# Half-size products for three quarters of v, and DMA transposes for k, in a linear-attention block

## The diff under test

Passes 1 to 3 keep eight row groups of v (NVG = 8); the other 24 become six v quads (NVQ = 6) of seven products each, with the tokens as stationary operand and 128 columns of weights moving, 32 matmuls to a product. Their snapshots and evictions are on VectorE, with the bias put in; `x_sums` moves from row groups 8 to 23 to row groups 0 to 7, two at a time. P1 of the next v quad goes ahead of P4 and P3. The 16 copies of w_o go behind the loads of the first 16 quad chunks of pass 1. In passes 1 to 3, `scores` makes no transposes and ScalarE no `ktok` copies: the SyncE queue issues a DMA transpose per unit, into four `ktok` buffers, woven with the output transposes.

```diff
+NVQ = 6
+NVG = QK0 - 4 * NVQ
+NCV = NVG // 8
+NQA = NVQ + NQ
...
-                ktok = [sb(f"ktok{i}", [128, 512], BF16, cy) for i in range(2)]
+                ktok = [sb(f"ktok{i}", [128, 512], BF16, cy) for i in range(4)]
...
+            def transpose_k(p, n):
+
+                u, h, s = p * 32 + n, n // 2, n % 2
+                sync.wait_ge(s_kq, tile_place(p, h, s))
+                sync.wait_ge(s_kv, u - 3)
+                sync.dma_start_transpose(
+                    out=blocks(ktok[u % 4][:, :]),
+                    in_=kbuf(p, h)[:, s * 512:(s + 1) * 512]
+                    ).then_inc(s_ktd[u % 4], 16)
...
                     if p > 0 and i == QK0:
-                        for n in range(27):
-                            transpose_out(p * 32 + n, p, n // 2, n % 2)
+                        for qd in range(NQ):
+                            k0 = qd // 2 * 4
+                            z = 2 * (qd - 2)
+                            if z > 0:
+                                transpose_out(p * 32 + z - 1, p, (z - 1) // 2, 1)
+                            if qd % 2 == 1:
+                                transpose_k(p, k0)
+                            if z >= 0:
+                                transpose_out(p * 32 + z, p, z // 2, 0)
+                            if qd % 2 == 1:
+                                transpose_k(p, k0 + 1)
+                                transpose_k(p, k0 + 2)
+                                transpose_k(p, k0 + 3)
...
-                        if i == QK0:
-                            for qd in range(NQ):
-                                if qd + 1 < NQ:
-                                    weight_sums(p, qd + 1)
-                                load_chunk(c0 + 4 + qd + 3)
+                        if i == NVG:
+                            for a in range(NQA):
+                                if a + 1 < NQA:
+                                    weight_sums(p, a + 1)
+                                load_chunk(c0 + NCV + a + 3)
+                                if p == 1 and a < 16:
+                                    narrow_o(a)
...
-                    if p == 1 and i < QK0 and i % 2 == 0:
-                        gpsimd.wait_ge(s_mm, mm_group(p, i))
-                        narrow_o(i // 2)
...
-            def k_tokens(u):
-                scalar.wait_ge(s_kt, u + 1)
-                if u >= 2:
-                    scalar.wait_ge(s_kv, u - 1)
-                scalar.copy(ktok[u % 2][:, :], pxt[u % 2][:, 0:512]).then_inc(s_kft, 1)
...
+            def snapshot_v(p, a, k):
...
+                vector.wait_ge(s_mm, mm_product(p, a, slot))
+                vector.tensor_tensor(blocks(xy[k]), blocks(bank_of("x", p, a)[:, :]),
+                                     bias_v(p, a, (0, 1, 1)[k]), ALU.add
+                                     ).then_inc(s_vsnap, 1)
...
+            def quads_v(p):
+                snapshot_v(p, 0, 0)
+                for a in range(NVQ):
+                    evict_vq(p, a, 0)
+                    snapshot_v(p, a, 1)
+                    snapshot_v(p, a, 2)
+                    evict_vq(p, a, 1)
+                    if a + 1 < NVQ:
+                        snapshot_v(p, a + 1, 0)
+                    evict_vq(p, a, 2)
+                    evict_vq(p, a, 3)
...
-                    if p > 0 and 8 <= i < 24:
-                        x_sums(p, i - 8)
+                    if p > 0 and i < 8:
+                        x_sums(p, 2 * i)
+                        x_sums(p, 2 * i + 1)
+                    if p > 0 and i == NVG:
+                        quads_v(p)
...
+                if a < NVQ:
+                    for m in range(4):
+                        for k in range(8):
+                            last = tensor.matmul(
+                                bank[:, m * 128:(m + 1) * 128],
+                                tokens(k, m * 128, 128), weights(k),
+                                start=(fresh and m == 0 and k == 0), stop=(k == 7),
+                                skip_group_check=True)
...
+            def quads_v(p):
+                product(p, 0, P1)
+                for a in range(NVQ):
+                    product(p, a, P2)
+                    if a == 0:
+                        tensor.wait_ge(s_sx, p * 8)
+                    product(p, a, P6)
+                    product(p, a, P5)
+                    product(p, a, P7)
+                    product(p, a + 1, P1)
+                    product(p, a, P4)
+                    product(p, a, P3)
...
-                if u >= 2:
-                    tensor.wait_ge(s_st, u - 1)
-                for j in range(4):
-                    c0 = s * 512 + j * 128
-                    last = tensor.transpose(pxt[u % 2][:, j * 128:(j + 1) * 128],
-                                            k[:, c0:c0 + 128], identb[:, :])
-                last.then_inc(s_kt, 1)
+                if p == 0:
+                    if u >= 2:
+                        tensor.wait_ge(s_st, u - 1)
+                    for j in range(4):
+                        c0 = s * 512 + j * 128
+                        last = tensor.transpose(pxt[u % 2][:, j * 128:(j + 1) * 128],
+                                                k[:, c0:c0 + 128], identb[:, :])
+                    last.then_inc(s_kt, 1)
...
-                tensor.wait_ge(s_kft, u + 1)
+                if p == 0:
+                    tensor.wait_ge(s_kft, u + 1)
+                    tokens = ktok[u % 2]
+                else:
+                    tensor.wait_ge(s_ktd[u % 4], 16 * ((u - 32) // 4 + 1))
+                    tensor.wait_ge(s_st, u - 1)
+                    tokens = ktok[u % 4]
```

More of the change, by code:

```diff
@@ L94 @@
 SUM_OF = {P7: 1, P6: 2, P5: 3, P4: 4}
-NGW = QK0 + NQ * NS + NG - FO0
-NCW = 4 + NQ + 8
+NVQ = 6
+NVG = QK0 - 4 * NVQ
+NCV = NVG // 8
+NQA = NVQ + NQ
+NGW = NVG + NQA * NS + NG - FO0
+NCW = NCV + NQA + 8
 def mm_base(p):
@@ L104, in mm_group, with product_order, mm_product, ts_base @@
 def mm_group(p, i):
-    if p == 0 or i < QK0:
+    if p == 0 or i < NVG:
         return mm_base(p) + i + 1
-    return mm_base(p) + QK0 + NQ * NS + i - FO0 + 1
-def mm_product(p, qd, slot):
-    return mm_base(p) + QK0 + qd * NS + slot + 1
+    return mm_base(p) + NVG + NQA * NS + i - FO0 + 1
+def product_order():
+    turn = [(0, P1)]
+    for a in range(NVQ):
+        turn += [(a, slot) for slot in (P2, P6, P5, P7)]
+        turn += [(a + 1, P1), (a, P4), (a, P3)]
+    turn += [(NVQ, slot) for slot in range(1, NS)]
+    return turn + [(a, slot) for a in range(NVQ + 1, NQA) for slot in range(NS)]
+PRODUCT_AT = {what: at for at, what in enumerate(product_order())}
+def mm_product(p, a, slot):
+    return mm_base(p) + NVG + PRODUCT_AT[a, slot] + 1
+def ts_base(p, a):
+    return ((p - 1) * NQA + a) * 4
 def chunk_base(p):
@@ L126, in chunk_of @@
     p, ci = divmod(c - NCHUNK, NCW)
-    kind = "v" if ci < 4 else "quad" if ci < 4 + NQ else "fo"
-    return p + 1, kind, ci - {"v": 0, "quad": 4, "fo": 4 + NQ}[kind]
+    kind = "v" if ci < NCV else "quad" if ci < NCV + NQA else "fo"
+    return p + 1, kind, ci - {"v": 0, "quad": NCV, "fo": NCV + NQA}[kind]
 def chunk_done(c):
@@ L168, in banks_in_turn @@
         for i in range(NG):
-            if p > 0 and i == QK0:
-                for qd in range(NQ):
+            if p > 0 and i == NVG:
+                for a in range(NQA):
                     x, w, z = free
[L172 to L175, removed]
+                    take(("x", p, a), x)
+                    take(("w", p, a), w)
+                    take(("z5", p, a), z)
+                    take(("z3", p, a), z)
                     free[:] = [w, x, z]
-            if p > 0 and QK0 <= i < FO0:
+            if p > 0 and NVG <= i < FO0:
                 continue
@@ L243, in build_nc @@
     lnb_in = nc.dram_tensor("lnb", [128, NT], F32, kind="ExternalInput")
+    wvq_in = nc.dram_tensor("w_vq", [NVQ, 128, 4096], F32, kind="ExternalInput")
     identb_in = nc.dram_tensor("identb", [128, 128], BF16, kind="ExternalInput")
@@ L342, in build_nc @@
         s_ot = [sem(f"ot{i}") for i in range(4)]
+        s_ktd = [sem(f"ktd{i}") for i in range(4)]
         s_stg = [sem(f"stg{i}") for i in range(2)]
@@ L389, in build_nc @@
         s_snap = sem("snap")
+        s_vsnap = sem("vsnap")
         s_wo = sem("wo")
@@ L467, in transpose_x @@
                 if m == 0:
-                    sync.wait_ge(s_mm, mm_product(p - 1, NQ - 1, P3))
+                    sync.wait_ge(s_mm, mm_product(p - 1, NQA - 1, P3))
                 sync.wait_ge(s_xn, g + 1)
@@ L582, in load_chunk @@
                 if kind == "quad":
+                    src = wvq_in[n, :, :] if n < NVQ else wqk_in[n - NVQ, :, :]
                     for j in range(4):
@@ L612, in load_chunk, with weight_sums @@
                                      ).then_inc(s_w[sl][j], 16)
-            def weight_sums(p, qd):
-                c = chunk_base(p) + 4 + qd
-                n = ((p - 1) * NQ + qd) * 4
+            def weight_sums(p, a):
```

(157 more changed lines are left out.)

10 lines of the change are left out of this document (4 added, 6 removed).

## What the kernel has to compute

```
xn = layernorm(x)                                # x: 8 x 4096 x 2048
q, k, v = xn @ Wq + bq, xn @ Wk + bk, xn @ Wv + bv   # 16 heads of 128
qf, kf = elu(q) + 1, elu(k) + 1
# chunks of 128 tokens; state before a chunk: kv_ex, ksum_ex
out = (qf @ kv_ex + tril(qf @ kf.T) @ v) / (qf @ ksum_ex + row sums of tril + EPS)
s = out @ Wo + bo
g = silu((layernorm(x) * ln_w + ln_b) @ ternary(W))
y = x + s * g
```

## The kernel as it stood

| | |
|---|---|
| time, median of three runs | 2403.16 us (2403.0 to 2464.7) |
| profiled execution: time, span of its slowest core | 2395.68 us, 2394.1 us |
| TensorE busy | 2328.4 us, 97% |
| VectorE, ScalarE, GpSimd busy | 54%, 31%, 30% |
| chain that ended last | TensorE 89%, DMA 7%, VectorE 2% |
| HBM over the span | 189 GB/s |

### Profiler output for the unedited kernel

How to read it: one execution, slowest core, us unless ns; L and a number is a source line. 1 busy time by engine, 2 the same in 40 slices (tenths; PEclk the granted TensorE clock), 3 DMA queues, 4 the chain that set the end, 5 groups by cost and what they waited for, 6 DMA issues and landing times.

```text
span 2394.1 us, 40195 instructions; the slowest of 8 cores (2371.3 to 2394.1 us)
## 1 busy us (share of the span) xinstructions
PE 2328.4 (97%) x12746; PEld 1132.4 (47%) x12746; DVE 1302.6 (54%) x2675; ACT 750.6 (31%) x1337; POOL 715.1 (30%) x756
## 2 busy tenths in 40 slices
PE   5999999989999999999999999999999999999998
PEld 2445555434444455544444455554344445554443
DVE  5225777645633477755653267765554337675443
ACT  3135555224400355512310155542220035552000
POOL 0100000111112777511110477721111267761110
PEclk8999999999999999999999999999999999999999
DMA  8999677786789755557893356658897345554441
GB/s 202 196 225 197 148 177 164 189 215 200 189 144 129 126 89 91 131 174 218 228 206 68 60 87 91 90 141 244 189 215 157 55 71 96 91 125 141 150 154 71
DMA packets 211133, 355.10 MB, mean 148 GB/s; under 512 B 116720, under 2 KB 116720, under 8 KB 202736
## 3 DMA queue, kind: packets, MB, share of 16 engines
q0 software_dynamic: 72448, 209.75, 42.6%
q1 hardware_dynamic: 119040, 109.08, 18.3%
q10 hardware_dynamic: 19440, 33.69, 5.5%
HBM read 402.78 MB, written 50.33 MB: 189 GB/s over the span
## 4 chain that ended last, share of the span: by engine, by line
PE 89%; DMA 7%; DVE 2%; issue 1%; ACT 1%; ACTq 0%; DVEq 0%; POOL 0%; SPq 0%; POOLq 0%
PE pj L1332 48%; PE pj L1383 24%; PE pj L1349 9%; DMA y<-xys 2%; DMA xys<-x 2%; PE pa L1428 1%; PE px L1421 1%; DMA ring<-w_v 1%; PE px L1440 1%; PE po L1459 1%; PE po L1456 1%; DVE bst L942 1%; PE pj L1486 1%; DMA xln<-x 1%; DMA stg<-w_f 0%
## 5 line engine op out<-in xcount | busy, mean ns | idle before, releaser
L1332 PE MATMUL pj<-ring,big 128*128 128x512 bf16 x6144 | 1348.8, 381 | 22.3 <-DVE tf L1192 11.9
L1332 PEld LDWEIGHTS pj<-ring,big 128*128 128x128 f16 (+1 forms) x6144 | 600.5, 98 | 748.0 <-issue 45.7
L1383 PE MATMUL pj<-big,ring 128*128 128x512 f16 x2688 | 608.6, 379 | 9.1 <-ACT xys L728 5.1
L1383 PEld LDWEIGHTS pj<-big,ring 128*128 128x128 bf16 x2688 | 253.9, 98 | 292.6 <-issue 13.8
L974 DVE TENSOR_TENSOR big<-pj,brow 128x512 bf16<-128x512 f32 x128 | 88.5, 691 | 302.5 <-PE pj L1332 302.5
L728 ACT COPY xys<-pj 128x512 f32<-128x512 f32 x144 | 84.1, 584 | 479.1 <-PE pj L1383 479.1
L1349 PE MATMUL pj<-big,ring 128*128 128x512 f16 x1024 | 230.8, 379 | 0.0
L641 POOL DMA_DIRECT2D y<-xys x128 | 73.3, 574 | 415.7 <-DVE xys L1214 402.6
L1034 DVE SCALAR_TENSOR_TENSOR xys<-pj,lnr,xys 128x512 f32<-128x512 f32 x144 | 107.7, 748 | 146.9 <-ACT xys L728 112.5
L585 POOL DMA_DIRECT2D ring<-w_qk x192 | 104.1, 559 | 261.5 <-PE pj L1332 117.5
L1192 DVE SCALAR_TENSOR_TENSOR tf<-pj,r,c_b 128x512 f32<-128x512 f32 x128 | 94.8, 747 | 157.5 <-PE pj L1332 130.9
(11 more groups left out here) (119 smaller groups left out, 2081.6 us busy)
## 6 DMA issues: line engine op xcount, KB each, us to landing
ring<-w_qk POOLq DMA_DIRECT2D x192, 256.0 KB, 6.3
ring<-w_v POOLq DMA_DIRECT2D x64, 512.0 KB, 12.7
stg<-w_f SPq DMA_DIRECT2D x32, 1024.0 KB, 8.2
ring<-wscf POOLq DMA_DIRECT2D x64, 512.0 KB, 7.5
xys<-x ACTq DMA_DIRECT2D x128, 256.0 KB, 4.7
y<-xys POOLq DMA_DIRECT2D x128, 256.0 KB, 5.8
xln<-x SPq DMA_DIRECT2D x28, 1024.0 KB, 9.4
ring<-wsco POOLq DMA_DIRECT2D x48, 512.0 KB, 6.7
```

Source lines behind the costliest of these rows:

```text
L1332: last = tensor.matmul(bank[:, :], src(k, m), ring[c % 3][:, k * 512:(k + 1) * 512], start=(k == 0), stop=(k == NT - 1))
L1383: last = tensor.matmul(bank[:, :], ring[c % 3][:, w0:w0 + 128], rhs, start=(k == 0 and slot in (P1, P2, P5)), stop=(k == 7), skip_group_ch ...
```

## Measured

The edit saved 1.3% of the run time.

The changed kernel took 2371.67 and 2373.15 us; the ratio to the kernel before is 0.9872, 95% interval 0.983 to 0.9915, so some 31 us less of 2403. (The median of all four runs, 2414.14 us, lies above the forecast's upper end of 2396 because it holds two runs in which one die ran at a lower clock, as some of the kernel before do; only the other runs are compared.) The profiled execution took 2373.15 us, the span of its slowest core 2371.4.

A forecast was written before the change was run, and what follows sets the result against it. The prediction took TensorE to bound the kernel where the change acts: 5.4 us from v plus 7.4 from k's transposes, 12.8 a pass, 38 in three passes, less 3 given back, gives 2368 us, between 2350 and 2396.

The forecast's parts named there:

- 16 from v: V stage, passes 1 to 3: seven products of short matmuls instead of eight row groups' worth save 5.4 us a pass.
- 22 from k's transposes: TensorE's queue, passes 1 to 3: removing 128 transpose matmuls of 0.0575 us saves 7.4 us a pass.
- less 3: Whole kernel: 3 us of the gain given back for late sums and the first pass with copies.
- the term mis-sized: V stage: 1,344 matmuls of 128 columns at 0.0575 us take 77.3 us a pass, replacing 82.7 us.
- The step that failed: TensorE's queue: k's transposes, 7.4 us a pass, lie wholly on the path, so removing them saves all of it.
- Busy for all of 14.43 us: Attention quad: TensorE was read as busy throughout its 14.43 us, hence as what bounds it.
- a transposed tile land in about 3 us: Attention quads: a DMA-transposed tile of k lands in about 3 us, with most of a quad to do so.
- w_o's copies in a place with room: Pass 1: w_o's copies, 25.1 us each to landing in full queues, go where queues are 0.86 busy instead of 1.00.
- The other way it could have gone: V stage: unhidden 0.10 us weight loads make v 134.4 us a pass, the kernel 133 us slower; slower given 0.10.

## Review

### Why the prediction was right in the total and wrong in its parts

The forecast was 2368 us by a gain of 38, 16 from v and 22 from k's transposes, less 3. The kernel took 2371.67 and 2373.15 us, some 31 us less. That the total holds is luck, for two errors cancel: by the stages that other transfers leave alone, v brought some 27 us in three passes and the transposes some 4.

**The main cause of the gain is v.** Six v quads replace 24 row groups in passes 1 to 3. In pass 2, v and the two quads behind it went from 140.04 to 130.91 us, and with k's transposes put back on TensorE they still took 130.77. That is 9.1 us a pass, some 27 us of about 31. (The time of that whole kernel shows less, 0.9929 of the time before, 0.9903 to 0.9955, or some 17 us; it also holds gate stages that vary from core to core by more than 10 us.) The forecast had 5.4 a pass. The mechanism was right and the term mis-sized: a matmul of 128 columns with weights of its own was put at 57.5 ns, read from four transposes over a stretch of 0.23 us, where another four in the same trace took 0.22. The long run of 1,280 took 55.8, so 1,344 cost 75.0 us where 77.3 were forecast. The 384 matmuls removed took 82.9, at 131.24 us for 608 of them in the kernel before. That brings 7.9 us. Some 1.3 more was not in the sum: the kernel before waited where q begins for VectorE to evict the last v tile, in its trace (waits of TensorE, 780 to 2200 us; total, times, longest):

```profile
PE pj L1383 <- DVE big L974: 3.8, 3, 1.3
```

In the changed kernel, where P1 of the next quad goes ahead of P4 and P3 of the one before, TensorE's waits hold none of this kind; that the new order alone removed it was not tried.

The Trainium skill's page "TensorE: Matmul & The Clock Gate" gives 55.6 ns from start to start for 128 columns at the full clock (section "Wait — 56ns, not 53.3ns?"); this trace agrees, 55.8. Its section "Back-to-back issue gap" puts a sustained stream of loads and matmuls at about 81 ns; the 1,280 matmuls here contradict that.

**The step that failed is that the transposes of k, taken from TensorE's queue, are all on the path**, 7.4 us a pass. In the fourteen attention quads of a pass they were 6.4 us of work and 0.7 to 1.1 us of time: 201.81 to 201.07 us in pass 2. Half of them stood between the products P7 and P4, where TensorE has to await ScalarE's copy of P7 anyway. The other half stood in the stretch from `outputs` to `outer`, which also has to await VectorE's normalisation, and made it only 0.04 us longer than that. Taken away, they left idle time: 0.98 us instead of 0.99 from `outputs` to P4, 2.58 instead of 2.62 to `outer`. This was shown twice from the other side, in the quads of pass 2: with the normalisation reading the shared PSUM bank first, the quads fell from 201.07 to 198.54 us; with three matmuls of the outer product also moved into the wait ahead of P4, to 196.33. With k's transposes moved to the DMA queue and v left as it was, there was no difference in the kernel's time that can be measured (1.0022 of the time before, 0.9975 to 1.0069). Only the last four units, which run among the long matmuls of the gate stage, gave back their full 0.92 us (224.50 to 223.57 in the last stage). "Busy for all of 14.43 us" was the misreading: a busy quad was taken for one without waits, though the 16 short matmuls ahead of P4 only filled the time of a wait. The Trainium skill's "PSUM — Partial Sum Buffer", section "PSUM bank collisions raise a hardware error", says why the wait for the bank that the normalisation still reads can't just be dropped: two engines may not access the same bank, in the same partitions, at the same time. No run here shows that, and an `outer` without the wait wasn't tried.

**What lies beside the path.** The forecast had a transposed tile land in about 3 us, and w_o's copies in a place with room. In the changed kernel k's transposes take 8.9 and 9.7 us by the median in pass 1, and the worst on core 3 took 20.7 us. There `outer` waited 5.6 us, and the attention quads of pass 1 took 209.58 us instead of 201.1. With w_o's copies left out no core waits for a transpose, and all take 201.14 to 201.23. With the copies kept and k's transposes on TensorE, all took 201.8 to 202.1: it takes both. What this adds to the measured time is not shown; 3 us had been allowed for it. In the profiled execution the slowest core had none of it: its extra time lay in the gate stages of passes 1 and 2, 235.0 and 230.0 us. Those vary from core to core before the change too (224.3 to 232.7 us in pass 2), and the reason stays open.

**The other way it could have gone**, weight loads of 0.10 us no longer hidden in long runs (2536 us), is out: in the v quads 71.46 us of loads lie within 71.50 us of matmuls.

### What to carry to other kernels

Work off the busiest engine's queue is a gain only where no wait ends last behind it: measure from the producer of that wait to its consumer, before and without the work, and not the work alone. Where a bank must be copied out between two products that add into it, independent work as long as the whole way there and back (here about 1 us for a copy of 0.59) fits in between at no cost; and the operation that frees a shared bank goes first. Two sets of transfers that each fit, bulk copies and small transposes that TensorE waits for, have to be looked at together.

### What the runs showed of the hardware that was not expected

A wait of TensorE can cost more than its length. On core 3 of the changed kernel, windows around the 4.46 us in which `outer` waited for a transpose:

```profile
793.60:800.00 6.40, 1.98 (x13) 0.77 (x10) 2.04 (x3) 1.28 (x2) 6.11 (x3) 0.86 1.26 94
800.00:806.00 6.00, 5.96 (x20) 2.48 (x21) 1.16 (x4) 0.82 (x2) 2.22 (x2) 0.58 1.05 152
806.00:812.00 6.00, 4.69 (x32) 2.31 (x31) 4.41 (x10) 2.52 (x4) 0.69 (x2) 1.00 1.33 103
```

```profile
800.43 5.89 PE L1497 MATMUL pj<-big,ring 128*128 128x512 f16 x16
```

The granted clock falls to a mean of 0.58 for the 6 us behind the wait, most of them at 1.2 GHz, and is at 2.4 GHz again from 806: the 16 matmuls (timeline) took 5.89 us instead of 3.61, another 2.3 us. A second wait there, of 1.17 us up to 811.9, left the clock at 1.00.

`x_sums` now begin beside GpSimd's first sums of weights. Timelines of GpSimd and of VectorE, core 5 of the changed kernel, pass 2:

```profile
1248.55 2.18 POOL L668 TENSOR_TENSOR ring<-ring 128x1024 bf16<-128x1024 bf16 x1
1250.87 2.40 POOL L670 TENSOR_TENSOR ring<-ring 128x1024 bf16<-128x1024 bf16 x1
```

```profile
1249.12 2.17 DVE L1103 TENSOR_TENSOR big<-big 128x1024 f16<-128x1024 f16 x1
1251.39 2.43 DVE L1105 TENSOR_TENSOR big<-big 128x1024 f16<-128x1024 f16 x1
...
1259.41 0.68 DVE L1103 TENSOR_TENSOR big<-big 128x1024 f16<-128x1024 f16 x1
```

An addition of 0.68 us takes 2.17 and 2.43 beside GpSimd's, each ending 0.55 us behind one of GpSimd's. It is off the path: in that pass the eight row groups take 27.56 us on all cores. The Trainium skill's "SBUF — State Buffer", section "Who interferes with whom", has VectorE and GpSimd share a pair of ports under an exclusive lock; these rows agree with it.
